# Output products of two tiles in five on the whole array, with block diagonal weights

## The chip, the cores and the metric

The kernel runs on one core of one Trainium2 chip. Its metric is the device time of one launch in microseconds; it took 2379.68 us before the change (median of 3 runs, 2376.25 to 2383.33). The engines are named as in the profile: PE is TensorE, PEld its weight loads, DVE is VectorE, ACT is ScalarE, POOL is GpSimd, SP issues most DMAs.

## The reference

One layer of a graph attention network over x of 50000 rows and 768 features (12 heads of 64), with 25000 edges sorted by destination:

```
h    = relu(layernorm(x))                       # per row
hv   = h.reshape(n, 12, 64)
ft   = einsum('nhd,od->nho', hv, W)             # the same 64x64 W for every head
e    = leaky_relu(a1[src] + a2[dst])            # a1, a2: ft weighted with attn_l, attn_r
w    = exp(e - segment_max(e, dst)[dst]);  alpha = w / segment_sum(w, dst)[dst]
agg  = segment_sum(alpha[:, :, None] * ft[src], dst)
res  = einsum('nhd,od->nho', hv, W_res)         # the same 64x64 W_res for every head
out  = x + relu((agg + res).reshape(n, 768))
```

The kernel moves W behind the sum: it sums alpha * h[src] per node first, and multiplies the sum with W at the end. So each node row needs, per head, one 64-long product with W_res (of its own h) and one with W (of its summed neighbours). These are the output products that the change is about.

## The kernel before

Nodes are worked in 79 groups of 5 tiles of 128 rows (395 tiles) and 4 windows (316 windows, each of 160 nodes and up to 64 edges per half of it). A tile goes through these stages, each on a queue of its own with waits on semaphores between them:

- SP loads its rows into a slot of `x_in`. DVE takes statistics (L619), POOL writes the normalised rows `hn` (L461), PE transposes them into `tp` (L941, `transposes`), ACT writes them with a Relu to `hT` (L538), features on the partitions.
- For the windows, POOL gathers source rows by an indirect DMA into `g_in` (L441), DVE takes statistics (L703), ACT normalises (L529), PE transposes (L941 again, `transposes_of_slots`), ACT copies to `heT` (L546). PE sums scores into `soft_bank` (L978, L982, `sum_scores`, once a group), DVE and ACT make the softmax (L758 to L779), and PE transposes its two results (L988, L989, `turn_alpha`). POOL weighs the gathered rows with alpha (L468), PE sums them per node into `gp` (L999, `aggregate`), and ACT copies that to `gT` (L554).
- `output` (L1001 to L1018) makes the output products of a tile in the two PSUM banks of `op`. `finish` (L733) on DVE then takes the Relu of `op` and adds x in place (L737, one instruction per bank), and SP stores the rows.

The order is written out by hand. Every engine runs `slots`: slot k works on tile k in the early stages, on window k-8 in `aggregate`, and on tile k-9 in `output` and `finish`. Five slots make a group; an iteration of the loop holds 30 slots (6 groups), and there are 11 such iterations between a first and a last part outside the loop. In slot 0 of a group PE issues, in this order: transposes of a tile, a transposition of scores, `aggregate`, transposes of slots, `sum_scores`, and `output` of the tile with number 1 in its group. In slot 1: transposes, `aggregate`, transposes of slots, `output` of tile 2, `turn_alpha`. In slot 2: transposes, transposes of slots, `output` of tile 3. In slot 3: transposes, `aggregate`, transposes of slots, `output` of tile 4. In slot 4: transposes, `aggregate`, `output` of tile 0, and the projection `project_a2` (L961).

In a tile's `output` each of the 6 pairs of heads is cut into four quarters: 64 nodes by 64 features of one head. A quarter is a 64x64 tile of the array; its stationary operand is 64 rows by 64 columns of `hT` or `gT`, its moving operand a 64x64 block of weights. Four quarters with W_res (L1013) and four with W (L1017) make a pair of heads. Bank a of `op` holds the heads of parity a. `wres_bd` and `w_bd` are 128x128 with the 64x64 weights twice on the diagonal and zeros elsewhere.

Of the kernel before, what the change touches and what calls it, by code (L numbers as in the profile page):

```python
# [10 lines left out]
N, F, E, H, D = 50000, 768, 25000, 12, 64  # L11
P = 128
# [4 lines left out]
TILES, WINS = 5, 4  # L17
# [19 lines left out]
X_RING, G_RING, HT_RING, O_SEMS = 15, 12, 10, 5  # L37
# [6 lines left out]
FRESH = P - 1  # L44
CHUNKS = -(-E // FRESH)
STEPS = 24


class Item:
# [25 lines left out]
def tile(i, k):  # L75
    return Item(i, k, BODY * TILES, NT)
# [30 lines left out]
def gnn(nc, x, edges, dst, w_t, w, w_res_t, attn_l_t, attn_r_t, out):  # L107
    ctx = ExitStack()
    with ctx:
# [19 lines left out]
        w_bd = sb("w_bd", [P, P])  # L129
        wres_bd = sb("wres_bd", [P, P])  # L130
# [36 lines left out]
        x_in = sb("x_in", [P, X_RING, F])  # L167
# [6 lines left out]
        hT = sb("hT", [P, PAIRS, HT_RING * P])  # L174
        heT = sb("heT", [P, WINS, F])
        gT = sb("gT", [P, PAIRS, SPAN])
# [50 lines left out]
        op = ps("op", [P, 2, 512])  # L227
# [379 lines left out]
        def _(dve):  # L607
# [45 lines left out]
            for g, (bank, b) in enumerate(spread_at):  # L653
                last = v.tensor_tensor(below[:, 2 * g:2 * g + 2, :], bank[:, b, 0:2 * ROW].rearrange("p (a c) -> p a c", a=2),
                                       base_c[:, 2 * g:2 * g + 2].unsqueeze(2).broadcast_to([P, 2, ROW]), ALU.is_lt)
# [24 lines left out]
            for a in range(2):  # L680
                halves_of = win_loc[:, :, :].rearrange("r (g a) s -> r g a s", a=2)[:, :, a, :]
                last = v.tensor_tensor(seg[:, :, 1, SLOTS * a + 1:SLOTS * a + SLOTS], halves_of[:, :, 1:SLOTS],
                                       halves_of[:, :, 0:SLOTS - 1], ALU.is_equal)
            step(last)
            step(v.tensor_scalar(seg[:, :, 0, :], seg[:, :, 1, :], 1.0, -LOW, ALU.subtract, ALU.mult))
            for g, (bank, b) in enumerate(spread_at):
# [4 lines left out]
                last = v.tensor_copy(idx_c[:, P * g:P * g + n], bank[:, b, P:P + n])  # L691
# [41 lines left out]
            def finish(t):  # L733
                dve.wait_ge(out_mm, t.count())
                rows_of = x_in[:, t.ring(X_RING), :].rearrange("p (q a d) -> p a q d", a=2, d=D)
                for a in range(2):
                    v.scalar_tensor_tensor(rows_of[:, a], op[:, a, 0:HALF].rearrange("p (q d) -> p q d", d=D), 0.0,  # L737
                                           rows_of[:, a], ALU.max, ALU.add).then_inc(o_done, 1)
# [83 lines left out]
            with dve.If(dve.value_load(crowded_i[0:1, 0:1], min_val=0, max_val=NT) > 0):  # L822
                for n in range(5):
                    dve.wait_ge(o_st[n], 16 * (NT // 5))
                for part in (c_sums, c_max, c_denom, c_pick):
                    last = v.memset(part, 0.0)
# [4 lines left out]
                with dve.Fori(0, CHUNKS) as c:  # L831
# [16 lines left out]
                    for n, rows_of in enumerate((c_src, c_dst)):  # L848
                        for half in range(2):
                            last = v.bn_stats(c_stats[:, 2 * n + half, :], rows_of[:, HALF * half:HALF * half + HALF])  # L850
# [4 lines left out]
                    for n in range(2):  # L855
                        last = v.bn_aggr(c_mv[:, n, :], c_stats[:, 2 * n:2 * n + 2, :].rearrange("p a b -> p (a b)"))
# [9 lines left out]
                    for half in range(2):  # L866
                        last = v.tensor_copy(c_hdT[:, HALF * half:HALF * half + HALF], tp[:, half, 0:HALF])
# [8 lines left out]
                    for g, (bank, b) in enumerate(spread_at):  # L876
                        last = v.tensor_tensor(c_masked[:, 4 * g:4 * g + 4, :],
                                               bank[:, b, :].rearrange("p (h s) -> p h s", h=4),
                                               c_low.unsqueeze(1).broadcast_to([P, 4, P]), ALU.add)
# [15 lines left out]
                    for half in range(2):  # L895
                        last = v.tensor_copy(c_gT[:, HALF * half:HALF * half + HALF], tp[:, half, 0:HALF])
                    step(23, last)
                    dve.wait_ge(c_pe, c * 7 + 7)
                    for half in range(2):
                        f = HALF * half  # L900
                        last = v.scalar_tensor_tensor(c_out[:, f:f + HALF], op[:, half, 0:HALF], 0.0,
                                                      c_dst[:, f:f + HALF], ALU.max, ALU.add)
# [3 lines left out]
        def _(pe):  # L906
            mm = nc.tensor.matmul
# [4 lines left out]
            for g in range(TG):  # L912
                bank, b = spread_at[g // 2]
                last = mm(bank[:, b, ROW * (g % 2):ROW * (g % 2) + ROW], within[:, P * g:P * g + P], rows_f[:, :], start=True,
                          stop=True)
# [87 lines left out]
            def output(i, k):  # L1003
                t, g = tile(i, k), group(i, k // TILES)
                j = k % TILES
                at_h, at_g = t.ring(HT_RING) * P, j * P
                wait(pe, o_done, t.count(back=1) * 2)
                pe.wait_ge(gT_done, window(i, g.off * WINS + min(j, WINS - 1)).count() * 2)
                pe.nop(nofuse=True)
                for p in range(PAIRS):  # L1010
                    for a, b in quarters:
                        d, n = slice(D * a, D * a + D), slice(D * b, D * b + D)
                        mm(op[n, a, D * p:D * p + D], hT[d, p, at_h + D * b:at_h + D * b + D], wres_bd[d, d],  # L1013
                           start=True, stop=False)
                    for a, b in quarters:
                        d, n = slice(D * a, D * a + D), slice(D * b, D * b + D)
                        last = mm(op[n, a, D * p:D * p + D], gT[d, p, at_g + D * b:at_g + D * b + D], w_bd[d, d],  # L1017
                                  start=False, stop=True)  # L1018
                last.then_inc(out_mm, 1)
# [26 lines left out]
            with pe.If(pe.value_load(crowded_i[0:1, 0:1], min_val=0, max_val=NT) > 0):  # L1046
                with pe.Fori(0, CHUNKS) as c:
# [11 lines left out]
                    for p in range(PAIRS):  # L1059
                        last = mm(c_a2_ps, c_hdT[:, P * p:P * p + P], v2[:, p, 0:H], start=(p == 0), stop=(p == PAIRS - 1))  # L1060
# [7 lines left out]
                    for h in range(H):  # L1068
                        bank, b = spread_at[h // 4]
                        last = mm(bank[:, b, P * (h % 4):P * (h % 4) + P], c_pick[:, h, :], c_scoreT, start=True, stop=True)  # L1070
# [11 lines left out]
                    for p in range(PAIRS):  # L1082
                        into = op[:, p // 3, P * (p % 3):P * (p % 3) + P]
                        mm(into, c_hdT[:, P * p:P * p + P], wres_bd[:, :], start=True, stop=False)
                        last = mm(into, c_gT[:, P * p:P * p + P], w_bd[:, :], start=False, stop=True)
# [30 lines left out]
```

## Time and profile before

| | us |
|---|---|
| median of 3 runs (lowest, highest) | 2379.68 (2376.25, 2383.33) |
| the profiled execution | 2368.52 |
| its span, first to last instruction | 2366.7 |
| PE busy | 2093.6 (88%) |
| DVE busy | 1651.5 (70%) |
| POOL busy | 1438.7 (61%) |
| ACT busy | 1286.0 (54%) |
| mean granted clock of PE | 0.976 |

The span is the profiled execution without its start and end. Busy time is the union of an engine's instructions. A matmul in fp32 is recorded as two matmuls and two weight loads, a transposition as one of each. The records of a PE matmul overlap, because the engine takes the next while the last ones drain; what one costs in a stream is read from the distance of starts, not from its duration.

### The profile page before, as it was taken

The numbers are of one execution on the slowest core, as the hardware profiler recorded it, in microseconds if no ns is written. First come the engines' busy times: TensorE is split into PE (matmuls) and PEld (weight loads), VectorE is DVE, ScalarE is ACT, GpSimd is POOL, SyncE is SP. The second block draws the span as 40 slices with busy tenths as digits, with TensorE's granted clock in tenths as the row PEclk, the third lists the DMA queues.
The fourth block names the chain that finished last, engine by engine and source line by source line (L and its number), as shares of the span: only waits on it lengthen the run. The fifth ranks groups of instructions, "written<-read, shape, count | busy, mean of one in ns | idle before, by whom it ended". The sixth has DMA issues, their size and how long they took to land.

```text
span 2366.7 us, 132517 instructions
## 1 busy us (share of the span) xinstructions
PE 2093.6 (88%) x55180; PEld 1899.7 (80%) x55180; DVE 1651.5 (70%) x4662; ACT 1286.0 (54%) x2688; POOL 1438.7 (61%) x1440
## 2 busy tenths in 40 slices
PE   2889998998998998999998998998988989999887
PEld 1688888888887887888887888887888878888887
DVE  6667776776776676776776776776776776767663
ACT  0555555555555555565555555555555555555553
POOL 4656665665665666666666665665666666666652
PEclk7899999999999999999999999999999999999999
DMA  3456665565655555565565565665665565555552
GB/s 116 127 176 191 194 192 168 187 196 169 192 179 179 181 182 181 182 195 179 181 194 179 184 193 175 189 192 174 194 190 175 190 192 179 179 178 185 179 173 99
DMA packets 159693, 422.48 MB, mean 179 GB/s; under 512 B 27700, under 2 KB 38569, under 8 KB 159036
## 3 DMA queue, kind: packets, MB, share of 16 engines
q1 hardware_dynamic: 133564, 335.17, 42.1%
q0 software_dynamic: 25472, 78.11, 12.9%
q8 instruction: 466, 7.63, 1.4%
q14 instruction: 191, 1.56, 0.2%
HBM read 303.95 MB, written 155.81 MB: 194 GB/s over the span
## 4 chain that ended last, share of the span: by engine, by line
PE 76%; issue 10%; ACT 6%; DVE 4%; POOL 2%; DMA 0%; POOLq 0%; ACTq 0%; DVEq 0%
PE gp L999 22%; PE tp L941 19%; PE op L1013 12%; PE op L1017 10%; PE soft_bank L961 6%; PE soft_bank L978 5%; ACT heT L546 2%; ACT hT L538 2%; DVE own L767 1%; DVE s L769 1%; PE soft_bank L988 1%; ACT gT L554 1%; PE soft_bank L968 1%; POOL g_in L468 1%; PE soft_bank L982 1%
## 5 line engine op out<-in xcount | busy, mean ns | idle before, releaser
L737 DVE SCALAR_TENSOR_TENSOR x_in<-op,x_in 128x384 f32<-128x384 f32 x790 | 401.9, 550 | 437.5 <-PE op L1017 431.0
L461 POOL TENSOR_SCALAR hn<-x_in,rstd,shift 128x768 f32<-128x768 f32 x395 | 386.7, 979 | 434.4 <-DVE shift L730 393.7
L1013 PE MATMUL op<-wres_bd,hT 64*64 64x64 f32 x18960 | 628.9, 223 | 17.0 <-issue 13.5
L1017 PE MATMUL op<-w_bd,gT 64*64 64x64 f32 x18960 | 610.5, 219 | 13.5 <-issue 12.3
L538 ACT ACTIVATE hT<-tp 128x384 f32<-128x384 f32 x790 | 346.0, 488 | 484.3 <-PE tp L941 482.1
L1013 PEld LDWEIGHTS op<-wres_bd,hT 64*64 64x64 f32 x18960 | 524.9, 134 | 84.9 <-issue 73.7
L999 PE MATMUL gp<-onehot,g_in 128*128 128x160 f32 x3792 | 586.5, 305 | 6.3 <-issue 5.5
L468 POOL TENSOR_TENSOR g_in<-g_in,alpha 128x768 f32<-128x768 f32 x316 | 463.9, 1469 | 165.8 <-DVE alpha L779 165.8
L999 PEld LDWEIGHTS gp<-onehot,g_in 128*128 128x128 f32 x3792 | 540.9, 194 | 9.5 <-issue 8.5
L1017 PEld LDWEIGHTS op<-w_bd,gT 64*64 64x64 f32 x18960 | 525.5, 135 | 20.9 <-issue 18.7
L554 ACT COPY gT<-gp 128x480 f32<-128x480 f32 x632 | 322.5, 562 | 380.8 <-PE gp L999 380.8
L619 DVE BATCH_NORM_STATS2 stats<-x_in 128x6 f32<-128x384 f32 x790 | 400.7, 549 | 49.6 <-DMA x_in<-in_x 45.8
L941 PE MATMUL tp<-ident,hn 128*128 128x128 f32 x2370 | 352.3, 285 | 57.9 <-issue 41.1
L441 POOL DMA_INDIRECT g_in<-in_x,idx x316 | 348.7, 1103 | 55.9 <-issue 48.0
L529 ACT ACTIVATE g_in<-g_in,shift,rstd 128x768 f32<-128x768 f32 x316 | 327.9, 1038 | 50.9 <-DVE shift L730 50.9
L546 ACT COPY heT<-tp 128x384 f32<-128x384 f32 x632 | 275.4, 491 | 139.0 <-PE soft_bank L982 112.0
L452 POOL TENSOR_TENSOR rstd<-veps,neg_half 128x4 f32<-128x4 f32 (+1 forms) x237 | 210.9, 890 | 223.6 <-DVE veps L724 221.7
L941 PEld LDWEIGHTS tp<-ident,hn 128*128 128x128 f32 x2370 | 261.0, 143 | 97.8 <-issue 81.2
L703 DVE BATCH_NORM_STATS2 stats<-g_in 128x6 f32<-128x384 f32 x632 | 317.1, 544 | 6.1 <-DMA g_in<-in_x,idx 6.1
L941 PE MATMUL tp<-ident,g_in 128*128 128x128 f32 x1896 | 273.2, 280 | 31.3 <-ACT hT L538 23.5
L941 PEld LDWEIGHTS tp<-ident,g_in 128*128 128x128 f32 x1896 | 220.9, 142 | 59.6 <-ACT hT L538 32.3
L961 PE MATMUL soft_bank<-hT,v 128*32 128x160 f32 x3792 | 156.0, 302 | 22.1 <-issue 21.3
(117 smaller groups left out, 1348.0 us busy)
## 6 DMA issues: line engine op xcount, KB each, us to landing
x_in<-in_x SPq DMA_DIRECT2D x395, 384.0 KB, 4.1
out<-x_in SPq DMA_DIRECT2D x395, 384.0 KB, 2.9
locq<-loc_dram SPq DMA_DIRECT2D x79, 160.0 KB, 3.7
segq<-seg_dram SPq DMA_DIRECT2D x79, 129.0 KB
g_in<-in_x,idx POOLq DMA_INDIRECT x316, 4.8
v<-v_dram SPq DMA_DIRECT2D x1, 384.0 KB
seg_dram<-seg SPq DMA_DIRECT2D x2, 129.0 KB, 2.0
loc_dram<-win_near SPq DMA_DIRECT2D x2, 64.0 KB, 1.7
```

What stands on the lines that cost most here:

```text
L441: nc.gpsimd.indirect_dma_start(g_in[:, m.ring(G_RING), :], None, x, bass.IndirectOffsetOnAxis(ap=idx[:, m.ring(G_RING):m.ring(G_RING) + 1] ...
L461: nc.gpsimd.tensor_scalar(hn[:, t.ring(2), :], x_in[:, t.ring(X_RING), :], rstd[:, at, 0:1], shift[:, at, 0:1], ALU.mult, ALU.add).then_in ...
L468: nc.gpsimd.tensor_tensor(of_slot, of_slot, by_head, ALU.mult).then_inc(scaled, 1)
L529: nc.scalar.activation(rows_of, rows_of, ACT.Relu, bias=shift[:, at, 1:2], scale=rstd[:, at, 1:2]).then_inc(he_done, 1)
L538: nc.scalar.activation(hT[:, 3 * b:3 * b + 3, at:at + P], tp[:, b, 0:HALF].rearrange("p (q n) -> p q n", n=P), ACT.Relu).then_inc(kept, 1)
L554: nc.scalar.copy(gT[:, 3 * b:3 * b + 3, at:at + 2 * NODES], gp[:, b, 0:6 * NODES].rearrange("p (q n) -> p q n", n=2 * NODES)).then_inc(gT_ ...
L619: last = v.bn_stats(stats[:, t.ring(3), half, :], x_in[:, t.ring(X_RING), HALF * half:HALF * half + HALF])
L737: v.scalar_tensor_tensor(rows_of[:, a], op[:, a, 0:HALF].rearrange("p (q d) -> p q d", d=D), 0.0, rows_of[:, a], ALU.max, ALU.add).then_in ...
L941: last = nc.tensor.transpose(tp[:, b, P * p:P * p + P], rows_of[:, f:f + P], ident[:, :])
L999: last = mm(gp[:, p // 3, at:at + 2 * NODES], g_in[:, r, P * p:P * p + P], onehot[:, r, 0:2 * NODES], start=True, stop=True)
L1013: mm(op[n, a, D * p:D * p + D], hT[d, p, at_h + D * b:at_h + D * b + D], wres_bd[d, d], start=True, stop=False)
L1017: last = mm(op[n, a, D * p:D * p + D], gT[d, p, at_g + D * b:at_g + D * b + D], w_bd[d, d], start=False, stop=True)
```

## The change

For tiles 1 and 3 of every group (158 of 395) the output products are made on the whole array: per pair of heads one matmul with all of `wres_bd` and one with all of `w_bd`, each with 128 rows and columns stationary and 128 columns moving. Their result for the pair lies in 128 neighbouring columns of `op`, three pairs in each bank, so `finish` reads `x_in` in two halves and not by parity of the head. Both output functions keep their waits and their one semaphore increment at the end. The other 237 tiles stay as they were.

```diff
@@ -44,6 +44,7 @@
 STEPS = 24
+PAIRED = (1, 3)
@@ -733,6 +734,8 @@
             def finish(t):
                 dve.wait_ge(out_mm, t.count())
                 rows_of = x_in[:, t.ring(X_RING), :].rearrange("p (q a d) -> p a q d", a=2, d=D)
+                if t.off % TILES in PAIRED:
+                    rows_of = x_in[:, t.ring(X_RING), :].rearrange("p (a q d) -> p a q d", a=2, d=D)
                 for a in range(2):
@@ -1008,6 +1011,11 @@
                 pe.nop(nofuse=True)
                 for p in range(PAIRS):
+                    if j in PAIRED:
+                        into = op[:, p // 3, P * (p % 3):P * (p % 3) + P]
+                        mm(into, hT[:, p, at_h:at_h + P], wres_bd[:, :], start=True, stop=False)
+                        last = mm(into, gT[:, p, at_g:at_g + P], w_bd[:, :], start=False, stop=True)
+                        continue
                     for a, b in quarters:
```

On PE, slot 0 of a group, before: the score sums of the group (L978, L982), the output of tile 1, and the next slot's transposes. x4 is the number of matmuls in a row; the pair of rows L1013, L1017 stands six times.

```order
L978 MATMUL soft_bank<-heT,v_cols 32x128 x24
L982 MATMUL soft_bank<-onehotT,a 32x64 x8
L1013 MATMUL op<-wres_bd,hT 64x64 x4
L1017 MATMUL op<-w_bd,gT 64x64 x4
...
L941 MATMUL tp<-ident,hn 128x128 x6
```

The same place after (the lines of the file are moved by 3, and those of the quarters by 8); the pair of rows L1016, L1017 stands six times.

```order
L981 MATMUL soft_bank<-heT,v_cols 32x128 x24
L985 MATMUL soft_bank<-onehotT,a 32x64 x8
L1016 MATMUL op<-wres_bd,hT 128x128
L1017 MATMUL op<-w_bd,gT 128x128
...
L944 MATMUL tp<-ident,hn 128x128 x6
```

48 matmuls of 64x64 have become 12 of 128x128 at the same place; nothing around them moved. In slot 2 of the group it is the same with the output of tile 3, with transposes (L941, L944) on both sides of it.

On DVE, the same group after, around the `finish` of tile 1 (L740 is the L737 of before):

```order
L725 TENSOR_SCALAR veps<-own 128x4
L740 SCALAR_TENSOR_TENSOR x_in<-op,x_in 128x384 x2
L731 SCALAR_TENSOR_TENSOR shift<-own,rstd 128x4
L761 TENSOR_TENSOR own<-soft_bank,z 128x128
L763 SCALAR_TENSOR_TENSOR own<-segq,own 128x128
L764 SCALAR_TENSOR_TENSOR m<-segq,own 128x128
L765 TENSOR_TENSOR diff<-own,m 128x128
```

Before, the row of `finish` reads `SCALAR_TENSOR_TENSOR x_in<-op,x_in 128x6x64 x2`; it stands at the same place, ahead of the first four steps of the softmax. The order on ACT, POOL and SP is unchanged.

## Rows read from the trace of the kernel before

**Rows 1.** The page, parts 1, 3 and 4: busy time, instruction queue, chain.
```profile
PE 2093.6 (88%) x55180; PEld 1899.7 (80%) x55180; DVE 1651.5 (70%) x4662; ACT 1286.0 (54%) x2688; POOL 1438.7 (61%) x1440
...
q8 instruction: 466, 7.63, 1.4%
...
PE 76%; issue 10%; ACT 6%; DVE 4%; POOL 2%; DMA 0%; POOLq 0%; ACTq 0%; DVEq 0%
```

**Rows 2.** Waits of PE: who waited for whom, total us, times, longest.
```profile
PE soft_bank L988 <- DVE s L769: 78.5, 77, 2.6
PE tp L941 <- issue: 48.7, 29, 4.3
...
PE soft_bank L961 <- issue: 21.3, 24, 1.7
...
PE op L1013 <- issue: 13.5, 25, 1.4
PE op L1017 <- issue: 12.3, 18, 3.2
PE soft_bank L968 <- issue: 9.7, 10, 1.9
PE gp L999 <- issue: 5.5, 6, 2.0
```

**Rows 3.** Timeline of PE, slots 0 and 1: start, length, instruction, count.
```profile
1201.16 0.41 PE L982 MATMUL soft_bank<-onehotT,a 80*32 80x64 f32 x16
1201.49 0.34 PE L1013 MATMUL op<-wres_bd,hT 64*64 64x64 f32 x8
1201.66 0.30 PE L1017 MATMUL op<-w_bd,gT 64*64 64x64 f32 x8
...
1202.83 0.30 PE L1017 MATMUL op<-w_bd,gT 64*64 64x64 f32 x8
1203.05 0.88 PE L941 MATMUL tp<-ident,hn 128*128 128x128 f32 x6
1203.76 1.80 PE L999 MATMUL gp<-onehot,g_in 128*128 128x160 f32 x12
1205.40 0.82 PE L941 MATMUL tp<-ident,g_in 128*128 128x128 f32 x6
1206.15 0.34 PE L1013 MATMUL op<-wres_bd,hT 64*64 64x64 f32 x8
1206.32 0.30 PE L1017 MATMUL op<-w_bd,gT 64*64 64x64 f32 x8
...
1208.93 0.27 PE L989 MATMUL soft_bank<-ident,s 128*128 128x128 f32 x1
1209.04 0.82 PE L941 MATMUL tp<-ident,hn 128*128 128x128 f32 x6
```

**Rows 4.** Groups by line, all of the span: count, busy us, mean ns, idle before.
```profile
L999 PE MATMUL gp<-onehot,g_in 128*128 128x160 f32 x3792 | 586.5, 305 | 6.3 <-issue 5.5 <-POOL g_in L468 0.8
L941 PE MATMUL tp<-ident,hn 128*128 128x128 f32 x2370 | 352.3, 285 | 57.9 <-issue 41.1 <-POOL hn L461 14.7 <-ACT heT L546 2.0
```

**Rows 5.** Timeline of DVE in slots 0 and 1 of the same group.
```profile
1203.19 1.02 DVE L737 SCALAR_TENSOR_TENSOR x_in<-op,x_in 128x384 f32<-128x384 f32 x2 [3.50 <-PE op L1017]
...
1204.20 0.29 DVE L758 TENSOR_TENSOR own<-soft_bank,z 128x128 f32<-128x128 f32 x1
...
1208.29 0.42 DVE L769 TENSOR_TENSOR_SCAN s<-segq,own 128x128 f32<-128x128 f32 x1
```

**Rows 6.** Groups by line on DVE.
```profile
L737 DVE SCALAR_TENSOR_TENSOR x_in<-op,x_in 128x384 f32<-128x384 f32 x790 | 401.9, 550 | 437.5 <-PE op L1017 431.0
L619 DVE BATCH_NORM_STATS2 stats<-x_in 128x6 f32<-128x384 f32 x790 | 400.7, 549 | 49.6 <-DMA x_in<-in_x 45.8
...
L743 DVE TENSOR_TENSOR onehotT<-locq,own 80x512 f32<-80x512 f32 x79 | 53.2, 673 | 0.0
```

**Rows 7.** Timeline of PE at the edge of a loop iteration.
```profile
1430.59 1.53 PE L941 MATMUL tp<-ident,hn 128*128 128x128 f32 x6 [4.31 <-issue]
...
1432.35 3.17 PE L999 MATMUL gp<-onehot,g_in 128*128 128x160 f32 x12
```

**Rows 8.** Windows there: stretch, us, busy by engine, PEclk, DMA share, GB/s.
```profile
1432.00:1435.00 3.00, 3.00 (x13) 2.97 (x12) 0.00 (x0) 0.87 (x3) 1.00 (x1) 0.50 0.10 35
```

## The prediction

> **What bounds the kernel now.** I read the busy times and the chain first. PE is busy for 2093.6 us of 2366.7, 88%, and holds 76% of the chain that ended last; the next engine, DVE, is busy for 70% [rows 1]. So PE sets the pace, and the question is what its idle time is. The waits of PE say: 78.5 us for DVE's last softmax step, once a group, and six rows ended by "issue", in which PE waits for nothing that the profile shows: 48.7 + 21.3 + 13.5 + 12.3 + 9.7 + 5.5 = 111.0 us [rows 2]. Then I read the timeline of PE in one group [rows 3]: block follows block without idle time from the score sums to the end of slot 1's output. A change of the length of an output block there moves everything behind it.
>
> **The cost of a quartered block.** A row of 8 records is four matmuls of 64x64 in their two passes. From 1201.66 to 1202.83 there are 10 such rows, 1.17 us, 0.117 us each [rows 3]. A block has 12 of them: 1.40 us. Around it there is more than that, which I read where it stands between blocks of the whole array [rows 3]:
> - into it: the transposes ahead take 1205.40 to 1206.15 = 0.75 us, where 6 at 0.109 (below) would be 0.65: 0.10 us;
> - its first row takes 1206.15 to 1206.32 = 0.17 instead of 0.117: 0.05 us;
> - out of it: 1202.83 + 0.117 = 1202.95, and the next block starts at 1203.05: 0.10 us;
> - the six transposes after it take 0.71 us instead of 0.65: 0.06 us.
> Together 0.31 us, so a quartered block between two whole-array blocks costs 1.71 us. The Trainium skill has a rule on this, in "TensorEngine Tiling (Array Packing)", Key Properties: a change of the tiling mode drains the engine. The 0.31 us are what this trace shows for one way in and out; without the rule's drain the block would cost 1.40 us.
>
> **The cost of a block on the whole array.** The trace has no matmul of 128 stationary columns with 128 moving ones in fp32, but two neighbours. `aggregate` has 160 moving columns: 12 records from 1203.76 to 1205.40, 1.64 us, 0.137 us each [rows 3]. By columns, 128 of 160, this is 0.109 us. The transposes have 128 columns, and from one to the next, 1208.93 to 1209.04, it is 0.11 us [rows 3]. The two agree, and I take 0.109. The number of records decides as much: `aggregate` has 316 x 6 = 1896 matmuls and 3792 records, so two each, while the transposes have 395 x 6 = 2370 and one each [rows 4]. The new matmuls are of `aggregate`'s kind: 12 matmuls, 24 records, 24 x 0.109 = 2.62 us. Bounds: with one record each 12 x 0.109 = 1.31 us, and if a record cost as much as with 160 columns 24 x 0.137 = 3.28 us.
>
> **The sum on PE.** Tile 3 stands between transposes, so all four switching costs go: 2.62 - 1.71 = +0.91 us. Tile 1 follows the score sums, which use 32 columns of the array (the 32 in L982's form), so the switch on the way in (0.10 + 0.05 us) stays, and only the one on the way out goes: 2.62 - 1.40 - 0.16 = +1.06 us. Per group +1.97 us, times 79 groups +156 us.
>
> Does anything hide it? The one wait of PE that comes every group is that for DVE's s in slot 1, 78.5 / 79 = 1.0 us. It could swallow slot 0's share if the softmax ran free of the output. It does not: DVE waits 3.50 us for the output of tile 1, then does `finish` and only then starts the softmax (1204.20), which ends at 1208.29 + 0.42 [rows 5]. A later end of tile 1's output moves both the softmax and PE's slot 1 by the same amount, and the 1.0 us stay. Tile 3's output has no softmax behind it. The quartered block that remains in slot 1 runs beside the softmax, and its length does not change. So all of 156 us lies on PE's path.
>
> `finish` goes from 6 pieces of 64 to 384 in one piece. It takes 550 ns, and the statistics over 384 elements in one piece take 549; a two-operand instruction on 512 elements takes 673 ns, by elements 505 ns for 384 [rows 6]. Between 0 and -45 ns for each of two instructions, and only tile 1's stands ahead of the softmax: 0 to -7 us. I take 0, by the nearer row. It is hidden by the waits of DVE elsewhere (431.0 us for PE's output [rows 6]).
>
> **What the shorter instruction stream gives back.** PE issues 55180 matmul records and as many loads, and the instruction queue moved 7.63 MB in 466 packets [rows 1], 16 KB each. A changed tile has 48 records in place of 192, so 158 x 144 = 22752 of 110360 are gone, 20.6%. The 111.0 us of "issue" waits fall where PE runs through many short instructions, so I read them as PE waiting for its instructions. Ten of them stand at the edge of a loop iteration, about 4 us each (4.31 us at the one shown [rows 7]), 40 us together; a jump back costs the same after the change. Of the 71 us left, 13.5 + 12.3 = 25.8 us stand inside output blocks, of which 2 in 5 change, and 31.0 us ahead of L961 and L968 [rows 2], next to the output of tile 0, which stays quartered. The saving lies between 0 and 71 us. I take 30: more than the share of instructions (0.206 x 71 = 15 us), because the changed blocks run slowly and so give time to catch up, but not the half.
>
> The Trainium skill puts the cost of this elsewhere: "Runtime: NRT & Kernel Launch", Instruction fetch mechanics, says that instructions come in blocks of 16 KB, and that crossing into the next is mostly hidden. By that rule nothing is given back and the time would be 30 us above my sum. The packets of [rows 1] agree with the 16 KB; the waits of [rows 2], if they are of this kind, speak against "hidden".
>
> After the loop's edge PE's granted clock was 0.50 of full, the lower level of 1.2 GHz, after 4.31 us in which it stood idle, and `aggregate` took 3.17 us instead of 1.80 [rows 3, 7, 8]. This happens about ten times and stays. The new blocks keep PE as busy as before, so I expect no new drop.
>
> **Sum.** 156 - 30 = +126 us on the profiled execution of 2368.5 (1.8 us of it outside the span): 2494.5. The median of the runs lies 11.2 us above the profiled one, so 2506 us.
>
> **Rivals.**
> - *Starved stream.* The quartered blocks are what starves PE, and with 20% fewer instructions all in-body issue waits go: 156 - 71 = +85, 2465 us. For it: these waits stand at and behind output blocks. Against: L961's follow tile 0's output, which does not change.
> - *Dear records.* The whole-array records cost 0.137 us, because a weight load of 128 columns sets the pace: 3.28 us a block, 0.66 more, +104 us for 158 tiles: 2610 us. Against: the transposes load 128 columns too, at 0.109 [rows 3].
> - *Hidden by the softmax wait.* DVE's s is not tied to tile 1's output after all, and PE's wait of 78.5 us takes up slot 0's share: 2506 - 78 = 2428 us. Against: the order on DVE, and the 3.50 us of idle time ended by the output [rows 5].
> - *Faster: one record per matmul.* If the whole-array matmul went through in one pass like the transposes, the block would take 1.31 us. The place is the same two blocks; tile 3 would save 0.40 us and tile 1 0.25, 51 us in all, and with nothing else the time would be 2379.7 - 51 = 2329 us. It decides from a record of under about 0.14 us per matmul (1.71 / 12), where two records take 0.218. Against: `aggregate`, with the same data type and both operands of data, has two records [rows 4].
>
> **Chances.** Forecast 0.77 (own range 2480 to 2540), starved stream 0.12, dear records 0.04, hidden 0.03, faster 0.03; 0.01 for something that cancels out. The range of 8 in 10 is 2458 to 2542: it takes the starved stream in, and at the top the case in which nothing is given back (2536). A measurement can tell about 0.3%, 7 us, from no change. Slower 0.96, same 0.01, faster 0.03.
>
> **What would show each step.** The timeline after should have blocks of 24 records of the form 128*128 128x128, 2.6 us from first start to the next block's first. Starts 0.109 us apart confirm the pace; 0.137 is the dear record, 12 records the faster rival. The transposes after tile 3 should start without the 0.10 us. PE's wait for DVE's s should stay near 78 us (0 if the softmax wait hides it). The rows ended by "issue" should sum to about 80 us, 40 of them at loop edges; at 111 nothing is given back, at 40 the stream was starved. Matmul records should number 55180 - 11376 = 43804. PE busy should rise to some 2250 us. The prediction is wrong if the time is under 2458 or if the blocks are of the forecast length and something else than issue waits takes the gain.

## The result

The changed kernel took 2444.14 us (median of 4 runs, 2442.71 to 2447.94) where the kernel before took 2378.82 on the same chip: the ratio is 1.0275, with a 95% interval of 1.0255 to 1.0295, so 65 us slower. The forecast was 2506 us in a range of 2458 to 2542. The direction was right; the change cost about half of the 126 us that were forecast, and the time lies below the range. One run of the later kernel with another order fell in a slow state of the chip and is left out of its figures; all other runs are of the fast state. The profiled execution of the changed kernel was its slowest run (2447.9 us, span 2446.1), so in the traces the difference is 79.4 us.

The page of the changed kernel, parts 1, 3 and 4, answers to [rows 1]:

```profile
PE 2217.5 (91%) x43804; PEld 2067.8 (85%) x43804; DVE 1657.5 (68%) x4662; ACT 1283.1 (52%) x2688; POOL 1438.4 (59%) x1440
...
q8 instruction: 375, 6.14, 1.1%
...
PE 80%; issue 7%; ACT 6%; DVE 3%; POOL 1%; POOLq 0%; ACTq 0%; DVEq 0%
```

There are 43804 matmul records, as counted ahead, and 91 instruction packets of 16 KB fewer, and "issue" in the chain is 7% instead of 10%. PE is busy for 124 us more, while the span grew by 79.

The timeline of PE over the output of tile 1, then of tile 3 (start, length, instruction, records), answers to [rows 3]:

```profile
1207.62 0.41 PE L985 MATMUL soft_bank<-onehotT,a 80*32 80x64 f32 x16
1207.96 0.49 PE L1016 MATMUL op<-wres_bd,hT 128*128 128x128 f32 x2
1208.29 0.39 PE L1017 MATMUL op<-w_bd,gT 128*128 128x128 f32 x2
1208.51 0.39 PE L1016 MATMUL op<-wres_bd,hT 128*128 128x128 f32 x2
...
1210.52 0.39 PE L1017 MATMUL op<-w_bd,gT 128*128 128x128 f32 x2
1210.74 0.82 PE L944 MATMUL tp<-ident,hn 128*128 128x128 f32 x6
1211.40 1.80 PE L1002 MATMUL gp<-onehot,g_in 128*128 128x160 f32 x12
...
1216.39 0.33 PE L991 MATMUL soft_bank<-ident,wt 128*128 128x128 f32 x1 [0.98 <-DVE s L772]
...
1218.50 0.39 PE L1016 MATMUL op<-wres_bd,hT 128*128 128x128 f32 x2
1218.72 0.39 PE L1017 MATMUL op<-w_bd,gT 128*128 128x128 f32 x2
...
1221.18 0.82 PE L944 MATMUL tp<-ident,hn 128*128 128x128 f32 x6
```

A row holds two records, and 20 of them take 1210.52 - 1208.29, which is 0.112 us a record. The block of tile 1 takes 1207.96 to 1210.74 = 2.78 us and that of tile 3 1218.50 to 1221.18 = 2.68 us, where a quartered one took 1.56 from its first start to the next block's [rows 3]. The transposes behind take 0.66 us instead of 0.71. PE's wait for DVE's s is 0.98 us, as before.

The waits of PE answer to [rows 2]:

```profile
PE soft_bank L991 <- DVE s L772: 80.2, 79, 2.6
PE tp L944 <- issue: 42.9, 10, 4.5
...
PE op L1021 <- issue: 8.8, 15, 1.0
PE soft_bank L964 <- issue: 7.3, 18, 0.7
PE op L1025 <- issue: 5.5, 9, 1.0
```

The softmax wait is unchanged (78.5 before). The rows ended by "issue" went from 111.0 to 64.5 us, where about 80 were forecast; 42.9 of it are the ten edges of loop iterations. None is left at `aggregate` or at L971.

**Where the time went.** To split it, I cut each trace into groups at the transposition of scores (L968, L971) and took, for each of the 24 blocks of a group, the distance from its first start to the next block's first. Its 15th percentile over 75 groups is the block without stalls; what the mean has above it is lost. The numbers are worked out from the traces, in us per group:

| | sum without stalls | mean | lost |
|---|---|---|---|
| before | 26.42 | 28.96 | 2.54 |
| after | 28.55 | 29.97 | 1.42 |

The means differ by 1.01 us, times 79 groups 80 us: the whole difference of the spans (79.4). It is made of +2.13 x 79 = +168 us of array time and -1.12 x 79 = -88 us of stalls. The prediction had +156 and -30. Block by block the array time is +1.17 us for tile 1 (2.78 - 1.56, less 0.055 in the transposes behind) and +0.97 for tile 3 (2.68 - 1.56, less 0.055 behind and 0.09 ahead). The stalls that went stood in the outputs of tiles 1 and 4 (0.22 and 0.33 us per group), ahead of and in the transposes of slots 3 and 0, and in part at the projection.

So the question is what gave back 88 us, and whether it was the shorter stream of instructions that did it.

**What a stall is.** Here is one of before in the middle of an output, in the timeline of PE:

```profile
1229.77 0.30 PE L1017 MATMUL op<-w_bd,gT 64*64 64x64 f32 x8
1229.89 0.29 PE L1013 MATMUL op<-wres_bd,hT 64*64 64x64 f32 x7
1231.27 0.21 PE L1013 MATMUL op<-wres_bd,hT 64*64 64x64 f32 x1 [1.09 <-issue]
1231.27 0.34 PE L1017 MATMUL op<-w_bd,gT 64*64 64x64 f32 x8
```

PE stops one record short of a row of eight, with operands that it used a moment ago and no semaphore to wait for. The DMA queues in the window from 1229.0 to 1230.2 us show one packet of instructions (queue, packets, MB, share of 16 engines):

```profile
q8 instruction: 1, 0.02, 5.1%
```

5.1% of 16 engines over 1.2 us are 1.0 us for this one packet of 16 KB. In the microsecond after it the queue moved nothing, and at 1231.27 PE went on. The last of the seven records started at 1229.96, so it is 1.31 us between starts that are normally not 0.06 apart; the row says 1.09 us, since the records' ends overlap the gap.

The stalls of this kind stand at places that are 256 records apart. I counted the records that PE, its weight loads and its sequencer leave behind each jump back of the loop, and took the starts that are over 0.4 us apart in the outputs, the projection and the transposition of scores, in ten iterations. Before, there are 57, and 47 of them stand at record 73 or 74 plus a multiple of 256; each of the 47 ends 1.2 to 1.6 us behind the end of an instruction packet. In the changed kernel there are 33, all at 201 plus a multiple of 256, 1.3 to 1.6 us behind a packet. So PE had run through one packet's instructions and waited for the next packet's, and the places at which it starves so are 256 records apart.

The other ten of before, one in each iteration, are of another kind, which stands in the output of tile 4. In 50 of the 60 outputs of tile 4 in the ten iterations two starts are 0.16 us or more apart, mostly about 0.23; they stand at no fixed place of the 256, and at the median 2.9 us behind the end of a packet. So these holds are not shown to be waits for instructions, and what causes them is open. The changed kernel has none of them, nor has the kernel with tile 3 alone, or the one with the filler matmuls below. They make up the 0.33 us a group that the output of tile 4 lost before: 26 of the 88 us. The other 62 us stood in the other blocks.

A short stall shows no idle time at all. That is why the sum of the "issue" rows (111 us) was under the time lost (2.54 x 79 = 200 us, the edges and the half clock behind them included).

### The profile page after: what moved, and what is told of

Same layout as the page of the kernel before. It is cut to its first block, busy times and chain, and to the rows that moved or that the text cites. A ratio compares the mean times of both kernels' runs of the same rounds, so it can differ in the third digit from the quotient of the medians.

```text
span 2446.1 us, 109765 instructions
## 1 busy us (share of the span) xinstructions
PE 2217.5 (91%) x43804; PEld 2067.8 (85%) x43804; DVE 1657.5 (68%) x4662; ACT 1283.1 (52%) x2688; POOL 1438.4 (59%) x1440
## 3 DMA queue, kind: packets, MB, share of 16 engines
q8 instruction: 375, 6.14, 1.1%
q14 instruction: 191, 1.56, 0.2%
## 4 chain that ended last, share of the span: by engine, by line
PE 80%; issue 7%; ACT 6%; DVE 3%; POOL 1%; POOLq 0%; ACTq 0%; DVEq 0%
PE gp L1002 21%; PE tp L944 17%; PE op L1016 9%; PE op L1017 9%; PE op L1021 5%; PE soft_bank L964 5%; PE soft_bank L981 5%; PE op L1025 4%; ACT heT L547 2%; ACT hT L539 2%; DVE own L770 1%; DVE s L772 1%; ACT gT L555 1%; PE soft_bank L991 1%; PE soft_bank L971 1%
## 5 line engine op out<-in xcount | busy, mean ns | idle before, releaser
L740 DVE SCALAR_TENSOR_TENSOR x_in<-op,x_in 128x384 f32<-128x384 f32 x790 | 403.3, 552 | 579.2 <-PE op L1017 457.4
L944 PE MATMUL tp<-ident,hn 128*128 128x128 f32 x2370 | 339.2, 280 | 60.9 <-issue 42.9
L1016 PE MATMUL op<-wres_bd,hT 128*128 128x128 f32 x1896 | 376.2, 280 | 1.9 <-DVE x_in L740 1.9
L1021 PE MATMUL op<-wres_bd,hT 64*64 64x64 f32 x11376 | 364.7, 222 | 10.0 <-issue 8.8
L1017 PE MATMUL op<-w_bd,gT 128*128 128x128 f32 x1896 | 367.6, 276 | 0.0
L1025 PE MATMUL op<-w_bd,gT 64*64 64x64 f32 x11376 | 352.0, 218 | 5.6 <-issue 5.5
L1021 PEld LDWEIGHTS op<-wres_bd,hT 64*64 64x64 f32 x11376 | 306.8, 134 | 52.3 <-issue 52.3
L944 PEld LDWEIGHTS tp<-ident,hn 128*128 128x128 f32 x2370 | 267.1, 143 | 88.3 <-issue 83.0
L1025 PEld LDWEIGHTS op<-w_bd,gT 64*64 64x64 f32 x11376 | 306.6, 135 | 7.0 <-issue 6.9
L1016 PEld LDWEIGHTS op<-wres_bd,hT 128*128 128x128 f32 x1896 | 288.2, 192 | 9.7 <-issue 2.3
```

The source lines that it names most:

```text
L944: last = nc.tensor.transpose(tp[:, b, P * p:P * p + P], rows_of[:, f:f + P], ident[:, :])
L1016: mm(into, hT[:, p, at_h:at_h + P], wres_bd[:, :], start=True, stop=False)
L1017: last = mm(into, gT[:, p, at_g:at_g + P], w_bd[:, :], start=False, stop=True)
```

## The experiments

Theory S at the start: a quartered output consumes PE's instructions faster than they arrive, and each tile put on the whole array costs its array time and gives back stalls. Against it: P, that the place of the 16 KB blocks in the loop body decides and any change of the number of instructions deals it anew; and A, that there is no give-back. Differences in us below are of medians in one set of runs on one chip, since the kernel before came out at 2369 to 2385 us between sets. "Given back" is the array time (79 times the change of the sum without stalls, block by block from the traces) less the measured difference.

**Tile 1 alone, tile 3 alone, tile 0 alone, all five.** The edits:

```diff
-PAIRED = (1, 3)
+PAIRED = (1,)            # e1_tile1
+PAIRED = (3,)            # e2_tile3
+PAIRED = (0,)            # e3_tile0
+PAIRED = (0, 1, 2, 3, 4) # e4_all
```

> Only tile 1 of each group on the whole array. Theory S (the quartered blocks consume PE's instructions faster than the instruction queue brings them, so each changed tile costs its array time and gives back starving at its own place): array time +1.17 us x 79 = +92 us, give-back some 45 us (the waits at the score sums and output of tile 1), so about 2379 + 47 = 2426 us, and with tile 3 alone the two differences add up to about the 65 us of the full change. Rival P (the place of the 16 KB instruction blocks relative to the loop body decides, and any change of the number of instructions deals it anew): the two halves do not add up to 65; either could be off by 30 us. Rival A (no give-back, my array time was too high): half of 65 us, 2411, with the starts of PE without stalls.

Measured: 2373.54 us against 2372.62, ratio 1.0001 (0.9983 to 1.0019). Array time +92 us, all of it given back, where 45 us were expected.

> Only tile 3 of each group on the whole array. Theory S: array time +0.97 us x 79 = +77 us, give-back some 40 us: about 2379 + 30 = 2410 us (tile 3's block stands among lighter ones, so its give-back may be smaller, up to 2440). Rival P: sum with the run of tile 1 is off 65 us by 30 or more. Rival A: 2411 us.

Measured: 2366.09 us, ratio 0.9971 (0.9951 to 0.9991). Array time +77 us, 84 given back, where 40 were expected.

> Only tile 0 of each group on the whole array; its output stands right before the projection, where most instruction waits were (ahead of L961 and L968). Array time: the way in is saved, the way out into 32 columns stays, +1.05 us x 79 = +83 us. Theory S: the waits at L961 (21.3 us) and L968 (9.7 us) go as well as those in this output, some 50 to 60 us in all: 2379 + 28 = 2407 us. Rival P: anything from 2400 to 2460. Rival A: 2379 + 33 = 2412 or more.

Measured: 2344.62 us, ratio 0.9893 (0.9864 to 0.9922): faster than both kernels. Array time +1.12 x 79 = 88 us, some 116 given back. Here are its waits of PE:

```profile
PE soft_bank L991 <- DVE s L772: 80.2, 79, 2.6
PE tp L944 <- issue: 33.1, 10, 3.7
...
PE op L1025 <- issue: 3.4, 10, 1.0
```

The waits ahead of the projection (L961 before) and behind it are gone; nearly all that is left of "issue" are the ten edges. The holds in the output of tile 4 are left, in all 60 of the ten iterations, and no row of the waits shows them.

> All five tiles on the whole array. Array time: about +1.05 us x 395 = +415 us. Theory S: nearly all of the starving in the loop body was already given back with two tiles (about 90 of about 125 us), so the other three tiles cost their full array time less 35 us: 2379 + 415 - 125 = 2669 us, and no wait of PE is ended by issue but those at the ten loop edges. Rival A (each tile costs what it cost on average in the first change, 65 / 2 per tile number): 2379 + 163 = 2542 us.

Measured: 2554.46 us, ratio 1.0784 (1.0749 to 1.0818), +182 us. The sum without stalls grew by only 4.22 us a group, 334 us, and not the 415 that I expected. One row says why:

```profile
PE tp L944 <- issue: 31.3, 10, 3.6
...
PE soft_bank L991 <- DVE s L772: 2.6, 1, 2.6
```

PE's wait for the softmax, 78.5 us before, was filled by the longer output of tile 2, which stands right ahead of it: that tile's array time cost nothing. 334 - 182 = 152 us were given back, and beside the edges no "issue" row is left. A falls with these four runs, though its 2542 us lies nearer to the last result than the 2669 of S: the starts show the array time in full, and time given back. The halves of the change also do not add: +1 and -7 us apart, +65 together. Each half alone gives back 84 to 91 us, both together 104 (169 - 65). S had expected the halves to add up to about 65 us. That they miss it by over 30 us was the sign that I had written down for P. It would also come out so if there were one amount of starving to be had, of which either tile takes most; these runs do not tell the two apart, and tile 0 alone gave back more (116 us) than tiles 1 and 3 together.

**Tile 2 alone, tiles 0 and 2.** `PAIRED = (2,)` and `PAIRED = (0, 2)`.

> Only tile 2 of each group on the whole array; its output stands in slot 1 just ahead of PE's 1.0 us wait for DVE's softmax, which in the run of all five tiles had shrunk from 78 to 2.6 us. Theory S (array time minus the starving given back): the array time of +1.0 us a group is paid out of that wait, so next to nothing is added on PE's path, while the instruction stream is 10% shorter. About 2.0 us or less of starving per group before; if a third of it goes, 0.6 us x 79 = 47 us: 2372 - 47 = 2325 us, and between 2300 and 2372. Rival C (the output's array time counts in full wherever it stands): 2372 + 80 - what is given back, 2370 to 2420. Rival P (only the place of the instruction blocks matters): 2320 to 2420, with PE's wait for DVE's s as before.

Measured: 2353.95 us against 2379.35, ratio 0.9892 (0.9848 to 0.9937). The lengths of the blocks bear out the free place: the block with its wait went from 2.61 to 2.71 us, and the transposes ahead lost 0.09. So the array time is 0 and 25 us were given back. It is half of what I expected of the stalls:

```profile
PE op L1025 <- issue: 24.8, 37, 1.4
...
PE tp L944 <- issue: 24.3, 6, 4.6
PE op L1021 <- issue: 19.0, 34, 1.3
```

The waits now stand in the outputs, those of tiles 1 and 4 above all. PE's waits for DVE's s are down to 2.2 us in all.

> Tiles 0 and 2 of each group on the whole array. Tile 0 alone adds 1.3 us a group of array time and gave back 1.8 us of starving; tile 2 adds almost nothing. Theory S: what is left to give back is 0.77 us a group less the loop edges (about 0.5), so at most 20 us under the run of tile 0 alone: 2325 to 2345 us, and slower than tile 2 alone if that one has already ended most of the starving. Rival C: 2400 us or more.

Measured: 2376.99 us, ratio 0.9991 (0.9973 to 1.0009). Against the kernel before in the same set it is 2 us faster, where tile 0 alone was 28 us faster, with an array time no greater; 90 us were given back instead of 116. The expectation (2325 to 2345) was missed. In its trace the output of tile 1 loses 0.34 us a group, and with tile 0 alone it loses nothing. I have no explanation from runs; the place of the packets in the loop body (P) would be one.

**Another order, the same instructions.**

```diff
+EARLY = (0, 4)
...
                     if j == 0 and last.exists():
                         turn_a2(last)
+                    if j in EARLY and tile(i, k - OUT_LAG).exists():
+                        output(i, k - OUT_LAG)
                     if there(agg):
                         aggregate(agg)
...
-                    if tile(i, k - OUT_LAG).exists():
+                    if j not in EARLY and tile(i, k - OUT_LAG).exists():
                         output(i, k - OUT_LAG)
```

> The kernel before with all outputs in quarters; only the order on PE is other: in slots 0 and 4 the output comes before the aggregation, so that the densest stretches of instructions (192 records of output beside 96 of the projection, and beside 128 of the score sums) are taken apart. The number of instructions and the work are the same. Theory S in its local form (PE starves where many short instructions stand together): part of the starving goes, 20 to 80 us: 2290 to 2350 us, unless the output now waits for DVE's finish of the tile before. Rival N (only the number of instructions matters, or its place in the 16 KB blocks): 2360 to 2390 us.

Measured: 2542.23 us (the median of three runs), ratio 1.0664 (1.0600 to 1.0727). The waits of PE:

```profile
PE soft_bank L989 <- DVE s L770: 79.8, 79, 2.6
PE op L1014 <- issue: 54.9, 52, 3.0
PE tp L942 <- ACT heT L547: 54.4, 79, 0.8
PE op L1014 <- DVE x_in L738: 44.6, 81, 1.2
```

The order made PE wait for ACT's copies of `heT` (behind the score sums, where the output used to cover them) and for DVE's `finish` of the tile before; the group without stalls became 28.48 us. The stalls grew too. It tells nothing for or against S, because so much else moved, and it is slower.

**Shifted instructions.** 128 empty instructions ahead of PE's first matmul, in the kernel before and in the changed one:

```diff
             mm = nc.tensor.matmul
 
+            for _ in range(128):
+                pe.nop(nofuse=True)
```

> The kernel before with 128 empty instructions ahead of PE's first matmul, so that the blocks of 256 instructions begin at other places of the loop body; they cost a few us once. Rival P (the place of the blocks in the body decides a large part of the starving): the time moves by 15 us or more either way, and the stalls in a group stand at other places. Theory S with fetch time alone: stalls move, their sum stays, 2375 to 2385 us.

Measured: 2382.13 us against 2379.35, ratio 1.0010 (0.9992 to 1.0028).

> The changed kernel with 128 empty instructions ahead of PE's first matmul. Theory T: the give-back does not depend on the place of the blocks, 2435 to 2455 us. Rival P (luck of the place): off 2444 by 15 us or more.

Measured: 2442.53 us against 2368.97, ratio 1.0318 (1.0283 to 1.0353). Neither time moved. The waits of PE in the shifted kernel before answer to [rows 2]:

```profile
PE tp L943 <- issue: 53.4, 31, 4.3
PE soft_bank L963 <- issue: 24.8, 24, 1.7
```

24 waits at the projection, the longest 1.7 us, as before the shift (21.3, 24 times, 1.7). Counted as above, 64 of its 76 stalls stand at record 73 or 74 plus a multiple of 256, as without the empty instructions, and in the shifted changed kernel all 30 stand at 201 plus a multiple of 256, as in the changed one. So the empty instructions did not move these places in the loop body, why is open, and the two runs say nothing for or against P.

The edits of the outputs did move them. The changed kernel has 1152 records fewer ahead of the loop, which is 4.5 times 256, and the places moved by 128, from 73 to 201; with tile 3 alone it is 576 records, 2.25 times 256, and they moved by 64, to 137 (39 of 39 stalls). So every run here that changes the number of instructions also moves the places at which PE can starve, and a difference between such runs holds both effects.

**Fewer instructions without a slow block.**

```diff
-                    for a, b in quarters:
+                    for a, b in quarters if j not in (1, 3) else []:
                         d, n = slice(D * a, D * a + D), slice(D * b, D * b + D)
                         mm(op[n, a, D * p:D * p + D], hT[d, p, at_h + D * b:at_h + D * b + D], wres_bd[d, d],
...
-                                  start=False, stop=True)
+                                  start=j in (1, 3), stop=True)
```

> The kernel before, all in quarters, but tiles 1 and 3 leave out their products with W_res (so their output lacks that term): 96 records instead of 192 in each. No array mode changes. Array time alone: 12 rows of four x 0.058 us = 0.70 us a tile, x 158 = 111 us less, 2268 us. Theory S (a denser stream starves, fewer instructions give time back): more than that goes, by 30 to 60 us, 2210 to 2240 us, and the issue waits of PE fall although no block became slower. Rival (give-back needs a slow block in which the stream catches up): about 2268 us, with the issue waits as before.

Measured: 2283.66 us against 2384.64, ratio 0.9596 (0.9521 to 0.9670), -101 us, where the array time is -111. Nothing was given back, within the interval of some 18 us either way; the stalls moved:

```profile
PE soft_bank L961 <- issue: 56.0, 33, 3.4
PE tp L941 <- issue: 41.1, 13, 4.6
```

The projection now loses 56.0 us instead of 21.3. The stream is 14% shorter, but each of its instructions still goes by at the old rate, and the time in which more could be fetched went with them; that this is the reason is argued, not shown. This was against S as I had written it, and for its rival.

**A slow block without fewer instructions.** Five whole-array matmuls ahead of the quarters, whose result is overwritten:

```diff
                 pe.nop(nofuse=True)
+                for n in range(5 if j in (1, 3) else 0):
+                    mm(op[:, 0, 0:P], hT[:, n, at_h:at_h + P], wres_bd[:, :], start=True, stop=True)
                 for p in range(PAIRS):
```

> The kernel before, and ahead of the quarters of tiles 1 and 3 five whole-array matmuls whose result is overwritten: array time of 10 x 0.112 = 1.12 us a tile plus or minus the switches, as much as the change added (1.07), but 20 records more instead of 144 fewer. Array time alone: 158 x 1.12 = +177 us, 2556 us. Theory T (the slow stretch lets the instruction queue catch up, whatever the count): a good part of the 88 us comes back, 2470 to 2510 us, with the issue waits down. Rival F (time without fewer instructions gives nothing): 2545 us or more, issue waits as before.

Measured: 2523.43 us against 2368.97, ratio 1.0669 (1.0629 to 1.0709), +154 us. The sum without stalls shows +2.55 us a group, 201 us, since the quarters now also pay a switch behind the filler. So 47 us were given back with 20 records a tile more; about 25 of them are the holds in the output of tile 4 (0.34 us a group before, 0.02 here), which are not shown to be waits for instructions. The truth lies between T and F, nearer to half. The waits of PE:

```profile
PE tp L941 <- issue: 44.6, 16, 4.5
PE soft_bank L961 <- issue: 41.8, 34, 2.1
...
PE op L1015 <- issue: 4.0, 9, 0.8
```

The stalls in the outputs are nearly gone (L1013 and L1017 had 25.8 us, L1015 and L1019 have 6.2), while the projection, which ends the dense stretch farthest from the slow blocks, starves more.

| instructions a tile | array time | given back, us |
|---|---|---|
| fewer (half of W_res) | less | -10 |
| fewer (tile 2), in place of an idle wait | the same | 25 |
| as before and 20 more (filler) | more | 47 |
| fewer (the change) | more | 104 |

These rows fit a ratio of instructions per time over a stretch of a few packets, and the change works on both sides of that ratio. They do not show it alone: each row also has its own places of starving, and tiles 0 and 2 together gave back 26 us less than tile 0 alone with fewer instructions.

**Less traffic beside the fetches.**

```diff
-                sp.dma_start(rows_of(t, out), x_in[:, t.ring(X_RING), :]).then_inc(o_st[t.ring(O_SEMS)], 16)
+                sp.dma_start(rows_of(t, out)[:, 0:D], x_in[:, t.ring(X_RING), 0:D]).then_inc(o_st[t.ring(O_SEMS)], 16)
```

> The kernel before, storing only the first 64 of each row's 768 features (the rest of the output is left out), so 142 MB less are moved; PE's instructions are the same. If the fetch of instruction blocks is slow because it shares the DMA engines with the data, the issue waits shrink and the time falls by 20 to 80 us. If the fetch has a fixed latency and PE simply outruns it, the time stays within 10 us of 2379.

Measured: 2331.44 us against 2384.64, ratio 0.9805 (0.9748 to 0.9863). The time lost per group fell from 2.54 to 1.99 us, 43 us in all, with the sum without stalls nearly unchanged (26.54 for 26.42). The instruction stream is the same, 466 packets. So part of the starving hangs on the kernel's own transfers. How it does is not shown. In the trace of before single packets take longer beside other traffic: the quarter of them with the least (about 1 GB/s) takes 1.00 us on average, the quarter with the most (229 GB/s) 1.28 us. But over all packets from 200 to 2200 us the mean is 1.13 us before and 1.14 us with the lighter stores.

**Fewer loop edges.** `BODY = 12` in place of 6, alone and with one tile on the whole array:

> The kernel before with 12 groups in a loop iteration instead of 6, so 4 edges instead of 10. Each edge shows an issue wait of about 4 us of PE and a stretch at half clock behind it of some 1.7 us: 6 x 5.7 = 34 us less, 2345 us. If the waits at the edges come from the fetch after a jump this holds; if the same time is lost in the straight code, 2379.

Measured: 2347.02 us against 2384.64, ratio 0.9869 (0.9818 to 0.9920). The expectation counted the edges wrongly: an iteration of 12 groups leaves 4 iterations and 3 jumps back, as the trace has it, so 7 edges went and not 6, and 7 x 5.7 = 40 us were to be expected. The result is 38 us by the medians and 31 by the ratio. The starving in the straight code changed as well (32.7 us of "issue" ahead of L1017, 12.3 before), so the 5 us an edge are an average of both.

> Tile 2 alone on the whole array, and 12 groups in an iteration. If the two gains add: 2379 - 25 - 34 = 2320 us. If the straight code starves the more the fewer edges there are: 2340 or more.

Measured: 2344.81 us, ratio 0.9866 (0.9813 to 0.9919): with tile 2 the gains do not add.

> Tile 0 alone on the whole array, and 12 groups in an iteration. Tile 0 alone had 0.77 us lost per group, of which about 0.7 at the edges (34 us of issue waits at ten edges, and the half clock behind). If the gains add: 0.9893 x 0.9869 of before, 2379 - 25 - 31 = 2323 us. If they do not, as with tile 2: 2345 us.

Measured: 2324.77 us against 2368.97, ratio 0.9816 (0.9781 to 0.9851): the best of the kernels here that compute all of the output, 44 us under the kernel before and about 120 under the changed one. With tile 0 the gains add in part: in full they would give 0.9893 x 0.9869 = 0.976, below the interval. The waits of PE:

```profile
PE soft_bank L991 <- DVE s L772: 81.0, 79, 2.4
...
PE tp L944 <- issue: 13.9, 12, 3.1
...
PE op L1021 <- issue: 5.9, 10, 0.9
PE op L1025 <- issue: 3.8, 5, 1.5
```

## Why the prediction was wrong

**What bounds the kernel.** Right: PE's path carried everything. No other engine came into the sum.

**The cost of a quartered block, with its switches.** Right. The quartered blocks that remained show the same 1.56 us, and behind a whole-array output the transposes lost 0.055 us and started without the drain.

**The cost of a whole-array block.** 24 records as forecast, so "one record per matmul" fell. The pace was 0.112 us for 0.109, and tile 1's first rows took 1207.96 to 1208.29 = 0.33 us, the switch kept, as forecast. The block is 2.68 us for 2.62. This is a term slightly under its size: +168 us for +156.

**Nothing hides it.** Right for tiles 1 and 3: PE's wait for DVE's s stayed at 80.2 us, and DVE waited 4.75 us for tile 1's output where it had waited 3.50:

```profile
1210.95 1.02 DVE L740 SCALAR_TENSOR_TENSOR x_in<-op,x_in 128x384 f32<-128x384 f32 x2 [4.75 <-PE op L1017]
```

"Hidden by the softmax wait" fell for this change. It is what happens to tile 2, which I dismissed in one sentence as the block that does not change.

**"Finish" in one piece.** 552 ns, for 550: nothing, as taken.

**What the shorter instruction stream gives back.** This is the step that failed. I took 30 us within bounds of 0 and 71; the traces show 88, the medians 104. Of the 88, 26 stand in the output of tile 4 and are not shown to be waits for instructions. Two things were wrong in it. First the bound: the 71 us are sums of idle time, and idle time leaves out what the ends of earlier records cover. From the distances of starts the loss was 2.54 us a group, 200 us, of which about 57 are the edges with their half clock; so some 140 us of stalls of both kinds were to be had and not 71. "Starved stream", with this bound, would have come to 2379 + 168 - 140 = 2407 us, and the result lies between that and my forecast. Second the scaling: I weighed the saving by the share of instructions, with an addition for the slow blocks. The runs point the other way: fewer instructions with no time added on PE's path gave -10 and 25 us, more time alone gave 47 us (25 of them in the output of tile 4), and the two together 104. How much of each number comes from the moved places of the stalls is open.

**The edges of the loop.** Right that they stay: 42.9 us in ten waits. The trace after has a stretch at half the clock at each of the ten.

**The rule of "Runtime: NRT & Kernel Launch", Instruction fetch mechanics.** The Trainium skill says there that instructions come in blocks of 16 KB, each fetched while the one before runs, mostly hidden. The packets agree (6.14 MB in 375). "Mostly hidden" does not hold in this kernel: the stall shown above cost 1.3 us, and of the 88 us that went with the change, 62 stood outside the holds of tile 4's output. By its other sentence, that a jump out of the two blocks at hand stalls the fetch, the edges are as they should be: PE waits for about 4 us at each here.

What stays open: what holds PE in the output of tile 4, why tiles 0 and 2 together gain 26 us less than tile 0 alone, and with it how much of a given run is owed to where the places of starving fall in the body. No run moved those places and nothing else. Nor was it settled how far ahead PE's fetch reaches.

## What to carry to other kernels

Where PE runs through many short matmuls in quarters of the array, read its stalls from the distances of starts and not from idle times, and hold them against the instruction queue; the array time that packing saves can be lost to the fetch. A few whole-array blocks can then be free or better than free, if they stand where the stream is densest (the output before the projection: -28 us) or where PE waits anyway (the one before the softmax's end: -25 us); the gains of two such blocks did not add (tiles 0 and 2: -2 us, tiles 1 and 3: +65). Price a change by both terms, array time and instructions per time, and try it block by block.

## What the runs showed of the hardware

- Four 64x64 matmuls side by side go by in 0.058 us a pass, but PE at this rate uses 16 KB of instructions in about 2 us, while one packet takes 1.0 us and PE goes on 1.2 to 1.6 us after it; its stalls stand at places 256 records apart.
- 142 MB fewer stores gave back about 43 us of stalls with the same stream of instructions; the packets were not shorter on average (1.14 us for 1.13).
- An fp32 matmul of 128x128 by 128 columns costs 2 x 0.112 us in a stream; a switch from quarters to the whole array and back costs about 0.3 us.
- Seven loop edges fewer were worth 38 us by the medians (31 by the ratio), some 4 to 5 us each; at an edge PE waits about 4 us, and behind most of them it runs a stretch at 1.2 GHz.
